# A transformer stack on 8 cores: a turned softmax matrix, ScalarE's order, and stacked odd query rows

## The chip, the cores and the metric

The kernel runs on the 8 cores of one Trainium2 chip, each with a slice of the batch (8 of 64 sequences of 32 tokens, so 256 rows of 256 numbers). The metric is the device time of the slowest core, in microseconds (us).

## The reference, cut to what matters

Twelve residual layers: four times cross attention, self attention (or a linear form of it) and a feed-forward part. They are called L0x, L0a, L0f, L1x, ... L3f. Two of them matter here.

```
L3_xattn (and L0_xattn), 16 heads of 16, 32 query rows, 32 of the 64-wide context rows are seen (causal):
  qp = q @ Wq.T;  k, v = split(latent_kv @ Wkv_expand.T)
  attn = softmax(causal(qh @ kh.T / 4));  out = (attn @ vh) @ Wout.T

L2_xattn, 16 heads, K = 128, D_C = 64, D_CQ = 192, R = 64:
  q_big  = (hidden_q @ Wq.T per head) @ w_kc_q        # [.., 192]
  q_r    = q_big @ W_qr ;  k_r = kv_rope @ W_kr       # [.., 64]
  scores = q_r @ k_r.T
```

In L2_xattn no nonlinear step lies between the weights, so the kernel multiplies Wq, w_kc_q, W_qr and W_kr into one 256x64 matrix a head, and w_kc_kv with Wo into another. The inner width 192 of w_kc_q and W_qr is 128 + 64: the "64 odd query rows".

## The kernel before, in words

`build` makes four levels with a barrier of all engines between them (`between_levels`): level 0 is L0x, L0a, L0f and the turning of the rows for L1x; level 1 L1x, L1a, L1f; level 2 L2x, L2a, L2f; level 3 L3x, L3a, L3f and the store. Each engine runs its own instructions in the order written, and semaphores tie them. A level's blocks follow one another through the semaphore of the block before (`level.done`).

**Attention of 16 heads (`small_attention_block`, line 271)** serves L0x, L0a and L3x. A core's 256 rows are TILES = 2 tiles of P = 128 rows, each 4 sequences (BT) of S = 32. The keys are spread block-diagonally (`kbd`), so that one matmul gives the scores of 8 heads of a sequence: `p_s[t]` is 128 rows by 16 heads by 32 keys (line 416). VectorE subtracts the maximum (`shift`), ScalarE takes the exponential (line 521), VectorE sums, inverts and multiplies (`probabilities`, lines 586 to 590), and then turns the shares: four STREAM_TRANSPOSE (line 597), one a sequence, write 32x32 blocks into `pbd[t]`, which is block-diagonal over the sequences and was zeroed by GpSimd (`Diagonals`, line 233). `mix(t)` (line 430) multiplies: 16 matmuls with 32 stationary columns and 128 moving ones. `mixed(t)` copies to `oT` (line 502), `way_out(t)` multiplies by Wo (line 438), `add(t)` adds to x (line 603). The values are made by `values()` (TensorE line 387, ScalarE line 517) after both scores. VectorE does shift 0, shift 1, probabilities 0, probabilities 1, `aside`, add 0, add 1.

For L3x GpSimd zeroes two `v2` of 128x512 and two `pbd` of 128x2048 at the end of its work in level 2.

**The products of weights (`LatentProducts`, line 2172)** fill level 0. They are a list of 49 steps, each on one of two PSUM banks: TensorE makes a step, ScalarE copies it out (`kept`), and step n waits for the copy of step n-2. The first 16 (way1, keys: four groups g of four heads) are for L1x, one is a mean for L0f, and the last 32 are eight groups of two heads for L2x in the order head(g-1), query(g), row(g-1), way2(g). `query` multiplies W_qr by W_kr for a pair of heads (lines 2316 and 2317), into `wr`; `head` multiplies w_kc_q by that (lines 2325 and 2326) into `w1`; `row` multiplies Wq by that (line 2335). Weights come in two slots by DMAs that SyncE's queue (groups 0, 1) and ScalarE's queue (the others) issue; ScalarE issues that of group g+2 right after its copy that ends the use of a part (in the first groups all three parts after the last keys).

Where the steps run is written by hand. TensorE and ScalarE call `filler.pe` and `filler.act` at places of the other blocks, with counts from `FILLS = {"L0x": (0, 5, 0, 3, 0, 1, 1), "L0a": (0, 9, 1, 1, 1, 0, 2)}` and, in L0f, (0, 1, 3, 3, 2, 6). `rows_ahead_block` runs what is left. In the attention ScalarE did exp 0, exp 1, values, then all of fill 1 (5 steps in L0x, 9 in L0a), then `mixed(0)`.

## Time and profile before

| what | value |
|---|---|
| three runs | 602.64, 607.22, 609.16 us; median 607.22 us |
| the profiled execution | 603.15 us |
| its span on the slowest core (core 4) | 601.4 us; the other cores 573.1 to 595.6 us |
| outside the span | 1.75 us |
| TensorE busy | 508.9 us, 85% |
| VectorE, ScalarE, GpSimd busy | 332.5, 191.0, 135.9 us |

The profile is of one execution. A row of a timeline is: start in us, duration in us, engine, line, operation, output and inputs, shapes, count, and in brackets how long the engine had been idle and what released it. A f32 matmul leaves two records, so x8 are four matmuls. PE is TensorE's matmul, PEld its weight load, DVE is VectorE, ACT ScalarE, POOL GpSimd, ACTq ScalarE's DMA queue.

### The profile page before, as it was taken

The numbers are of one execution on the slowest core, as the hardware profiler recorded it, in microseconds if no ns is written. First come the engines' busy times: TensorE is split into PE (matmuls) and PEld (weight loads), VectorE is DVE, ScalarE is ACT, GpSimd is POOL, SyncE is SP. The second block draws the span as 40 slices with busy tenths as digits, with TensorE's granted clock in tenths as the row PEclk, the third lists the DMA queues.
The fourth block names the chain that finished last, engine by engine and source line by source line (L and its number), as shares of the span: only waits on it lengthen the run. The fifth ranks groups of instructions, "written<-read, shape, count | busy, mean of one in ns | idle before, by whom it ended". The sixth has DMA issues, their size and how long they took to land. (4 is left out here: it accounts for less than half of the span.)

```text
span 601.4 us, 7993 instructions; the slowest of 8 cores (573.1 to 601.4 us)
## 1 busy us (share of the span) xinstructions
PE 508.9 (85%) x3027; PEld 364.6 (61%) x3028; DVE 332.5 (55%) x736; ACT 191.0 (32%) x503; POOL 135.9 (23%) x117
## 2 busy tenths in 40 slices
PE   2768879999998989988997778999998999766863
PEld 1445656777765666586665456666786787543632
DVE  2766932212447754760673538784759784256535
ACT  2323333322216542452252114672010421041133
POOL 3500001003950002020002000002658069800003
PEclk9987776657999999999997898899999997976757
DMA  8995534417700006000000008962213000000000
GB/s 227 321 297 183 152 102 136 123 31 266 325 1 0 1 19 267 1 1 0 1 1 0 1 0 225 408 252 71 83 71 141 2 1 1 0 0 1 1 0 18
DMA packets 17582, 56.08 MB, mean 93 GB/s; under 512 B 4144, under 2 KB 7888, under 8 KB 15112
## 3 DMA queue, kind: packets, MB, share of 16 engines
q1 hardware_dynamic: 12648, 44.69, 21.3%
q10 hardware_dynamic: 4896, 10.89, 6.1%
q8 instruction: 24, 0.39, 0.3%
q14 instruction: 14, 0.11, 0.1%
HBM read 55.31 MB, written 0.26 MB: 92 GB/s over the span
## 5 line engine op out<-in xcount | busy, mean ns | idle before, releaser
L2756 DVE TENSOR_TENSOR L2a_t<-L2a_p_p,L2a_rope 64x512 f32<-64x512 f32 (+1 forms) x48 | 33.1, 690 | 14.1 <-PE L2a_p_p L2632 13.1
L2571 POOL TENSOR_TENSOR L2a_qk<-L2a_t 128x512 f32<-128x512 f32 x16 | 21.0, 1310 | 68.2 <-DVE L2a_t L2756 68.2
L2112 DVE TENSOR_TENSOR L1x_qr<-L1x_p_s,L1x_tabQ 128x256 f32<-128x256 f32 x32 | 12.1, 420 | 30.5 <-PE L1x_p_s L1938 30.5
L2895 POOL TENSOR_TENSOR L1a_og<-L1a_og,L1a_row 128x512 f32<-128x512 f32 x8 | 8.1, 1039 | 78.8 <-DVE L1a_row L3186 78.8
L126 ACT ACTIVATE rstd<-row_moments,eps 128x2 f32<-128x2 f32 (+1 forms) x12 | 3.5, 296 | 53.9 <-DVE row_moments L121 53.9
L1634 POOL TENSOR_TENSOR L3f_sum<-L3f_act,L3f_powers 128x512 f32<-128x512 bf16 x4 | 5.7, 1435 | 65.7 <-DVE L3f_powers L1716 65.7
L2708 ACT COPY L2a_v<-L2a_p_p 128x512 f32<-128x512 f32 x8 | 4.7, 586 | 46.9 <-PE L2a_p_p L2649 46.9
L3036 PE MATMUL L1a_p_f<-L1a_out_wo,L1a_oT 128*128 128x256 f32 x64 | 17.5, 434 | 2.4 <-ACT L1a_oT L3095 2.4
L2071 ACT ACTIVATE L2x_pr<-L2x_p_s,L2x_st 128x257 f32<-128x257 f32 x32 | 14.9, 472 | 10.4 <-DVE L2x_st L2129 10.3
L2071 ACT ACTIVATE L1x_pr<-L1x_p_s,L1x_st 128x257 f32<-128x257 f32 x32 | 14.9, 473 | 8.7 <-DVE L1x_st L2129 8.7
L1938 PE MATMUL L1x_p_s<-L1x_hk,L1x_wc 128*128 128x256 f32 x64 | 17.4, 397 | 0.0
L2887 POOL TENSOR_SCALAR L1a_out_wo<-L1a_out_wo,L1a_gn 128x4096 f32<-128x4096 f32 x1 | 3.7, 3678 | 60.2 <-DMA L1a_out_wo<-in_L1a_wo 60.2
L3036 PEld LDWEIGHTS L1a_p_f<-L1a_out_wo,L1a_oT 128*128 128x128 f32 x64 | 13.7, 219 | 5.7 <-issue 2.5
L2129 DVE TENSOR_REDUCE L1x_st<-L1x_p_s 128x1 f32<-128x257 f32 x32 | 12.0, 419 | 7.5 <-PE L1x_p_s L1998 7.0
L1799 POOL TENSOR_TENSOR kvT<-kvT,kv_tabT 128x1028 f32<-128x1028 f32 x2 | 4.4, 2182 | 50.2 <-DMA kv_turned_cols<-in_ctxT 50.2
L2671 PE MATMUL L2a_p_f<-L2a_wo,L2a_oT 128*128 128x256 f32 x64 | 14.3, 382 | 1.0 <-DVE x_rows L2801 1.0
L2129 DVE TENSOR_REDUCE L2x_st<-L2x_p_s 128x1 f32<-128x257 f32 x32 | 12.0, 417 | 5.2 <-PE L2x_p_s L1998 4.7
L2671 PEld LDWEIGHTS L2a_p_f<-L2a_wo,L2a_oT 128*128 128x128 f32 x64 | 12.0, 190 | 3.5 <-DVE x_rows L2801 1.2
L1938 PEld LDWEIGHTS L1x_p_s<-L1x_hk,L1x_wc 128*128 128x128 f32 x64 | 12.7, 199 | 2.2 <-issue 0.4
L1578 POOL TENSOR_TENSOR L2f_qu<-L2f_qu,L2f_qd 128x512 f32<-128x512 f32 x4 | 9.0, 2276 | 19.4 <-DVE L2f_qd L1569 19.4
L2335 PE MATMUL prep_bank<-L1xw_w,L1xw_slot 128*128 128x64 f32 x64 | 13.4, 380 | 0.0
L1998 PE MATMUL L2x_p_s<-kvT,L2x_qT 64*128 64x257 f32 x64 | 12.1, 446 | 1.6 <-ACT L2x_pr L2071 1.1
(540 smaller groups left out, 1329.2 us busy)
## 6 DMA issues: line engine op xcount, KB each, us to landing
L1xw_slot<-in_L2x_joins ACTq DMA_DIRECT2D x16, 256.0 KB, 3.4
L1xw_slot<-in_L2x_joins ACTq DMA_DIRECT2D x8, 480.0 KB, 4.3
L1x_wq<-in_L1x_wq SPq DMA_DIRECT2D x1, 2048.0 KB, 13.2
L1x_wc<-in_L1x_wc SPq DMA_DIRECT2D x1, 2048.0 KB, 23.4
L1a_wqk<-in_L1a_wqk SPq DMA_DIRECT2D x1, 2048.0 KB, 10.8
L1a_wv<-in_L1a_wv SPq DMA_DIRECT2D x1, 2048.0 KB, 17.9
L1a_wg<-in_L1a_wg SPq DMA_DIRECT2D x1, 2048.0 KB, 21.2
L1a_out_wo<-in_L1a_wo SPq DMA_DIRECT2D x1, 2048.0 KB, 9.2
```

The source lines that it names most:

```text
L1578: self.nc.gpsimd.tensor_tensor(self.raw[n][:, r], self.raw[n][:, r], self.powers[n][:, r], ALU.add).then_inc(self.added[n], 1)
L1938: last = nc.tensor.matmul(bank_of_big(h)[:, j * ROWS:(j + 1) * ROWS], wc[:, h, j * P:(j + 1) * P], hk[h % 2][:, :], start=True, stop=True)
L1998: nc.tensor.matmul(score_bank(g)[:, 0:KEYS], qT[r, t, b, 4 * u:4 * u + 4, :].rearrange("p a n -> p (a n)"), kvT[t][r, b, :], start=True, s ...
L2071: nc.scalar.activation(pr[g % PR][:, :], score_bank(g)[:, 0:KEYS], ACT.Exp, bias=st[:, 0, g:g + 1], accum_out=st[:, 1, g:g + 1]).then_inc( ...
L2112: last = nc.vector.tensor_tensor(out[:, 0:2, t, :], a[:, 0:1, t, :].to_broadcast([P, 2, P]), tabQ[:, 0:2, :], ALU.mult)
L2129: nc.vector.tensor_reduce(st[:, 0, g:g + 1], score_bank(g)[:, 0:KEYS], AX.X, ALU.max, negate=True).then_inc(maxed, 1)
L2335: last = self.nc.tensor.matmul(bank[:, (2 * c + e) * KV:(2 * c + e + 1) * KV], wq[:, e * D + c * P:e * D + (c + 1) * P], self.w1[:, e, :], ...
L2571: nc.gpsimd.tensor_tensor(qk[:, f // N, G * (f % N):G * (f % N) + G, :], t1[m % 2][:, :, :], t2[m % 2][:, :, :], ALU.add).then_inc(qk_read ...
L2671: last = nc.tensor.matmul(p_f[:, 0:D], oT[:, h, :], wo[:, h, :], start=(h == 0), stop=(h == H - 1))
L2756: nc.vector.tensor_tensor(out[r, :, :], bank(use_of_group(m))[src, :, :], rope[src, tab:tab + 1, :].to_broadcast([rows, G, P]), ALU.mult). ...
L2895: nc.gpsimd.tensor_tensor(o, o, row[:, 5, G * n:G * n + G].unsqueeze(2).to_broadcast([P, G, V]), ALU.mult).then_inc(fin_ready, 1)
L3036: last = nc.tensor.matmul(p_f[:, 0:D], oT[:, h, :], wo[:, h, :], start=(h == 0), stop=(h == H - 1))
```

## The change

Three parts. (1) In L3x alone (`fours=True`) the softmax shares of four heads are turned at once by TensorE: `turn_shares` does four 128x128 transposes a tile into the bank of the scores, ScalarE keeps them (`keep_shares`, 128x512), and `mix_fours` does 16 matmuls with 128 rows of contraction (4 heads by 32 keys), 64 stationary and 32 moving columns. The values lie block-diagonally over the four heads (`v4`, zeroed by GpSimd: two of 128x1024), so they are made by 32 small matmuls (64 rows, 32 stationary and 64 moving columns) ahead of score 0, and kept by 8 copies of 32 partitions x 256. VectorE's 8 STREAM_TRANSPOSE go, and `v2` and `pbd` with them. (2) In L0x and L0a ScalarE does values and the first two filler steps (FIRST = 2) between exp 0 and exp 1. (3) In the L2x steps, W_qr's 64 odd rows of two heads lie on a block diagonal of 128 x 128, so `query` is two matmuls of the same form and one copy; w_kc_q's 64 odd columns of two heads are stacked on 128 partitions, so `head` is one matmul of 128 moving columns for both heads and two of 64. The load of a group is 64 columns wider in part 0 and 128 columns narrower in part 1.

```diff
 class Diagonals
-        self.v2, self.pbd = two("v2", [P, H // 2, 2, 2, 16]), two("pbd", [P, H, P])
+        if fours:
+            self.v4, self.pT = two("v4", [P, BT, H // 4, 4, 16]), two("pT", [P, H // 4, P])
+        else:
+            self.v2, self.pbd = two("v2", [P, H // 2, 2, 2, 16]), two("pbd", [P, H, P])
...
-            for buffer in (*self.v2, *self.pbd):
+            for buffer in (*self.v2, *self.pbd, *self.v4):
 small_attention_block, TensorE
+            def values_of_fours():
+                for t in range(TILES):
+                    for b in range(BT):
+                        for k in range(KC):
...
+                            for g in range(4):
+                                last = nc.tensor.matmul(
+                                    p_v[S * g:S * g + S, t * D + 64 * b:t * D + 64 * b + 64], rows,
+                                    wv[:, k, :].rearrange("p (j g n) -> p j g n", j=H // 4, g=4)[:, :, g, :],
+                                    start=(k == 0), stop=(k == KC - 1))
+            def turn_shares(t):
+                pe.wait_ge(scaled, t + 1)
+                for j in range(H // 4):
+                    last = nc.tensor.transpose(p_T[t][:, j * P:(j + 1) * P],
+                                               s[t][:, 4 * j:4 * j + 4, :].rearrange("p a n -> p (a n)"), ident[:, :])
+            def mix_fours(t):
+                pe.wait_ge(pT_ready, t + 1)
...
+                        last = nc.tensor.matmul(p_o[t][64 * e:64 * e + 64, c * P + S * b:c * P + S * b + S],
+                                                v4[t][:, b, j, :, :].rearrange("p a n -> p (a n)"),
+                                                pT[t][:, j, S * b:S * b + S], start=True, stop=True)
...
+            if v4 and on_pe:
+                values_of_fours()
             score(0)
             score(1)
-            values()
...
             fill(1)
-            mix(0)
+            if v4:
+                turn_shares(0)
+                mix_fours(0)
+            else:
+                mix(0)
             fill(2)
+            if v4:
+                turn_shares(1)
             way_out(0)
             fill(3)
-            mix(1)
+            if v4:
+                mix_fours(1)
+            else:
+                mix(1)
 ScalarE
+            if v4 and on_pe:
+                values_of_fours()
             for t in range(TILES):
                 act.wait_ge(shifted, t + 1)
                 nc.scalar.activation(s[t][:, :, :], s[t][:, :, :], ACT.Exp).then_inc(exped, 1)
-            values()
-            fill(1)
+                if t == 0 and not v4:
+                    values()
+                if t == 0 and filler:
+                    filler.act(act, FIRST)
+            if filler:
+                filler.act(act, FILL[1] - FIRST)
+            if v4:
+                keep_shares(0)
             mixed(0)
-            fill(2, 3)
+            if v4:
+                fill(2)
+                keep_shares(1)
+                fill(3)
+            else:
+                fill(2, 3)
 VectorE, probabilities(t), after the shares are scaled
+                if v4:
+                    return
 LatentProducts
-                nc.scalar.copy(self.wr[:, 0, :], bank[:, 0:2 * KV]).then_inc(kept, 1)
-                nc.scalar.copy(self.wr[0:KV, 1, :], bank[0:KV, 2 * KV:4 * KV]).then_inc(kept, 1)
+                nc.scalar.copy(self.wr[:, :, :].rearrange("p c n -> p (c n)"), bank[:, 0:4 * KV]).then_inc(kept, 1)
 to_query
-        self.nc.tensor.matmul(bank[:, 0:2 * KV], wqr[:, 0:P], wkr, start=True, stop=True)
-        return self.nc.tensor.matmul(bank[0:KV, 2 * KV:4 * KV], wqr[:, P:QD], wkr, start=True, stop=True)
+        for c in range(2):
+            last = self.nc.tensor.matmul(bank[:, 2 * c * KV:2 * (c + 1) * KV], wqr[:, c * P:(c + 1) * P], wkr,
+                                         start=True, stop=True)
 to_head
+        self.nc.tensor.matmul(bank[:, 0:2 * KV], rest, self.wr[:, 1, :], start=True, stop=False, skip_group_check=True)
         for e in range(2):
             one = slice(e * KV, (e + 1) * KV)
-            self.nc.tensor.matmul(bank[:, one], wc[:, e * KD:(e + 1) * KD], self.wr[:, 0, one], start=True, stop=False)
-            last = self.nc.tensor.matmul(bank[:, one], rest[:, e * KD:(e + 1) * KD], self.wr[0:KV, 1, one],
-                                         start=False, stop=True)
+            last = self.nc.tensor.matmul(bank[:, one], wc[:, e * KD:(e + 1) * KD], self.wr[:, 0, one],
+                                         start=False, stop=e == 1, skip_group_check=True)
```

## Rows read from the trace of the kernel before

**Rows 1.** the view of the cores: span and mean granted TensorE clock

```profile
core 4: 601.4 us, clock 0.877
core 5: 573.1 us, clock 0.924
```

**Rows 2.** timeline of the slowest core, TensorE at its lower clock

```profile
98.13 0.69 PE L2325 MATMUL prep_bank<-L1xw_wr,L1xw_slot 128*128 128x64 f32 x2
...
100.60 2.07 PE L826 MATMUL L0f_p_y<-L0f_had,L0f_hT 128*128 128x128 f32 x8
...
103.32 0.63 PE L2316 MATMUL prep_bank<-L1xw_slot 128*128 128x128 f32 x2
...
104.50 1.97 PE L2335 MATMUL prep_bank<-L1xw_w,L1xw_slot 128*128 128x64 f32 x8
```

**Rows 3.** the same timeline, TensorE at its full clock

```profile
75.58 1.10 PE L2335 MATMUL prep_bank<-L1xw_w,L1xw_slot 128*128 128x64 f32 x8
...
109.30 0.33 PE L2325 MATMUL prep_bank<-L1xw_wr,L1xw_slot 128*128 128x64 f32 x2
...
110.65 0.49 PE L2316 MATMUL prep_bank<-L1xw_slot 128*128 128x128 f32 x2
```

**Rows 4.** the page: issues of DMAs, KB each, us to landing

```profile
L1xw_slot<-in_L2x_joins ACTq DMA_DIRECT2D x8, 480.0 KB, 4.3
```

**Rows 5.** the waits from 64 to 138 us: us in total, times, longest

```profile
DVE x_rows L988 <- PE L0f_p_y L843: 11.7, 2, 10.7
```

**Rows 6.** timeline of the slowest core, end of L0x

```profile
27.83 1.30 ACTq L2228 DMA_DIRECT2D L1xw_slot<-in_L1x_joins  x3
...
38.70 0.43 DVE L605 BATCH_NORM_STATS2 stats<-x_rows 128x6 f32<-128x256 f32 x1
...
40.43 0.65 PE L2291 MATMUL prep_bank<-L1xw_slot 128*64 128x256 f32 x4 [2.23 <-DMA L1xw_slot<-in_L1x_joins]
...
41.39 0.30 ACT L126 ACTIVATE rstd<-row_moments,eps 128x2 f32<-128x2 f32 x1
```

**Rows 7.** timeline of the slowest core, L0a

```profile
60.29 0.63 ACT L521 ACTIVATE L0a_s<-L0a_s 128x512 f32<-128x512 f32 x1 [2.15 <-DVE L0a_s L581]
...
61.69 1.65 PE L2301 MATMUL prep_bank<-L1xw_slot 128*128 128x128 f32 x6 [2.13 <-ACT L0f_wmean L2262]
...
77.64 0.42 DVE L603 TENSOR_TENSOR x_rows<-x_rows,L0a_p_v 128x256 f32<-128x256 f32 x1 [2.62 <-PE L0a_p_v L438]
```

**Rows 8.** timeline of core 5, L0x

```profile
25.16 1.12 PE L2291 MATMUL prep_bank<-L1xw_slot 128*64 128x256 f32 x4 [2.78 <-DMA L1xw_slot<-in_L1x_joins]
...
27.32 2.90 DVE L597 STREAM_TRANSPOSE L0x_pbd<-L0x_s 32x512 f32<-32x512 f32 x4
```

**Rows 9.** timeline of the slowest core, level 2 to 3

```profile
520.65 3.57 POOL L233 MEMSET L3x_pbd<- 128x2048 f32 x2
...
521.30 0.43 DVE L1150 BATCH_NORM_STATS2 stats<-x_rows 128x6 f32<-128x256 f32 x1
...
524.99 0.25 DVE L121 BATCH_NORM_AGGREGATE row_moments<-stats 128x2 f32<-128x6 f32 x2 [3.27 <-PEq L3279]
```

**Rows 10.** the same timeline, attention L3x

```profile
534.28 1.98 PE L416 MATMUL L3x_p_s<-L3x_kbd,L3x_qT 128*32 128x256 f32 x32 [0.69 <-ACT L3x_qT L483]
...
539.85 2.90 DVE L597 STREAM_TRANSPOSE L3x_pbd<-L3x_s 32x512 f32<-32x512 f32 x4
...
542.81 1.96 PE L430 MATMUL L3x_p_q<-L3x_pbd,L3x_v 128*32 128x128 f32 x32 [5.50 <-DVE L3x_pbd L597]
...
549.96 1.13 PE L438 MATMUL L3x_p_v<-L3x_wo,L3x_oT 128*128 128x256 f32 x4 [0.52 <-ACT L3x_oT L502]
```

**Rows 11.** timeline of the slowest core, prices of small operations

```profile
49.90 0.49 PE L398 MATMUL L0a_p_k<-L0a_s,L0a_sixteens 128*32 128x32 f32 x32
...
528.29 1.11 PE L370 MATMUL L3x_p_t<-ident,L3x_xn 128*128 128x128 f32 x4
...
529.44 0.59 ACT L477 COPY L3x_xT<-L3x_p_t 128x512 f32<-128x512 f32 x1 [0.46 <-PE L3x_p_t L370]
```

More of the change, by code:

```diff
@@ L217, with __init__ @@
 class Diagonals:
-    ZEROED = 4
-    def __init__(self, nc, stack, level, tag, side="left"):
+    def __init__(self, nc, stack, level, tag, side="left", fours=False):
         def two(name, shape):
             return [stack.enter_context(nc.sbuf_tensor(f"{tag}_{name}{j}", shape, F32, side=side)) for j in range(2)]
-        self.v2, self.pbd = two("v2", [P, H // 2, 2, 2, 16]), two("pbd", [P, H, P])
+        self.v2, self.pbd, self.v4, self.pT = [], [], [], []
+        if fours:
+            self.v4, self.pT = two("v4", [P, BT, H // 4, 4, 16]), two("pT", [P, H // 4, P])
+        else:
+            self.v2, self.pbd = two("v2", [P, H // 2, 2, 2, 16]), two("pbd", [P, H, P])
         self.zeroed = level.sem(f"{tag}_zeroed")
+        self.ZEROED = len(self.v2 + self.pbd + self.v4)
         @level.block.gpsimd
         def _(pool):
-            for buffer in (*self.v2, *self.pbd):
+            for buffer in (*self.v2, *self.pbd, *self.v4):
                 nc.gpsimd.memset(buffer[:], 0.0).then_inc(self.zeroed, 1)
@@ L291, in small_attention_block @@
         FILL = FILLS.get(tag)
+        FIRST = 2
         def two(name, shape):
@@ L319, in small_attention_block @@
         p_s = [L.ps(f"p_s{t}", [P, H, S]) for t in range(TILES)]
+        p_T = [b[:, :, :].rearrange("p h n -> p (h n)") for b in p_s]
         p_n = p_k[:, 0:TILES * (S + 1)].rearrange("p (t n) -> p t n", t=TILES)
@@ L380, in _ @@
             project(p_q, wq, DC, lambda k: xT[:, k, :], q_psum)
+            def values_of_fours():
+                for t in range(TILES):
+                    for b in range(BT):
+                        for k in range(KC):
+                            at = slice(t * P + S * b, t * P + S * b + S)
+                            rows = cT[:, t, S * b:S * b + S] if cross else xT[:, k, at]
+                            for g in range(4):
[3 more added lines that the diff above has]
+                                    start=(k == 0), stop=(k == KC - 1))
+                last.then_inc(v_psum, 1)
+            def turn_shares(t):
[3 more added lines that the diff above has]
+                                               s[t][:, 4 * j:4 * j + 4, :].rearrange("p a n -> p (a n)"), ident[:, :])
+                last.then_inc(pT_psum, 1)
+            def mix_fours(t):
+                pe.wait_ge(pT_ready, t + 1)
+                if t == 0:
+                    pe.wait_ge(v_ready, 4 * TILES)
+                for b in range(BT):
+                    for j in range(H // 4):
+                        c, e = j // 2, j % 2
+                        last = nc.tensor.matmul(p_o[t][64 * e:64 * e + 64, c * P + S * b:c * P + S * b + S],
+                                                v4[t][:, b, j, :, :].rearrange("p a n -> p (a n)"),
+                                                pT[t][:, j, S * b:S * b + S], start=True, stop=True)
+                last.then_inc(o_psum, 1)
             def values():
@@ L507, in mixed, with values_of_fours, keep_shares @@
                                              bias=bv[:, c:c + 1]).then_inc(oT_ready, 1)
+            def values_of_fours():
+                act.wait_ge(v_psum, 1)
+                if zeroed:
+                    act.wait_ge(zeroed, scratch.ZEROED)
+                for t in range(TILES):
+                    bank = p_v[:, t * D:t * D + D].rearrange("p (b j n) -> p b j n", b=BT, n=16)
+                    for g in range(4):
+                        r = slice(S * g, S * g + S)
+                        nc.scalar.copy(v4[t][r, :, :, g, :], bank[r, :, :, :]).then_inc(v_ready, 1)
+            def keep_shares(t):
+                act.wait_ge(pT_psum, t + 1)
+                nc.scalar.copy(pT[t][:, :, :].rearrange("p j n -> p (j n)"), p_T[t]).then_inc(pT_ready, 1)
             def values():
@@ L2213 @@
     LAST = {"way2": (0,), "head": (1,), "row": (2,)}
-    COPIES = {"query": 2}
     def kept_after(self, n):
-        return sum(self.COPIES.get(kind, 1) for kind, _, _ in self.steps[:n + 1])
+        return n + 1
     def arrivals(self, g, part):
@@ L3388, in build @@
                 lora_ffn_block(nc, env, level, "L2f", lora, fp8)
-                diagonals = Diagonals(nc, late, level, "L3x", side="right")
+                diagonals = Diagonals(nc, late, level, "L3x", side="right", fours=True)
             between_levels(level)
@@ L3468, in on_diagonal @@
         return [np.block([[w[h], none], [none, w[h + 1]]]) for h in heads[::2]]
-    def padded(w, heads):
-        return [np.concatenate([w[h], np.zeros((P - w.shape[1], w.shape[2]), w.dtype)]) for h in heads]
     loads = []
```

17 lines of the change are left out of this document (12 added, 5 removed).

## The prediction

> **What bounds the kernel now.** I read the page's first part, then the cores, the 40 slices, the waits and the timeline. The chain of waits follows only the last level, so it could not be used for level 0. The cores differ with TensorE's granted clock: the slowest has 0.877 and 601.4 us, core 5 has 0.924 and 573.1 us [rows 1]. The same four matmuls take 1.97 us at one place and 1.10 at another [rows 2, 3]: these are the two levels of the clock (1.2 and 2.4 GHz), and every price of TensorE has two values.
>
> Each part of the change lies in another stage, with another thing that ends it.
>
> L0f on the slowest core, from about 92 us to the end of level 0 at 137, is set by TensorE's own filler steps. VectorE waits 11.7 us for the two last matmul groups of L0f [rows 5], while TensorE is packed with products. There the work that TensorE loses is time.
>
> The end of L0x on that core is set by a DMA: a filler step waits for slot 0's second load, issued at 27.83, until 40.43. ScalarE has to copy that step out before the logarithm of L0a's row moments, which starts at 41.39 although the statistics ended at 39.13 and their aggregation takes some 0.5 us more [rows 6].
>
> L0a is set by VectorE, nearly without a gap, up to its last add, which waits 2.62 us for TensorE [rows 7]. TensorE is late because it sat 2.13 us for the copy of the mean step, which ScalarE did only after exp 1 [rows 7].
>
> The barrier before level 3 is set by GpSimd's zeroing: it ends at 524.22, VectorE's last work at 521.73, and level 3 starts at 524.99 [rows 9].
>
> In L3x VectorE turns the shares, 2.90 us a tile, and TensorE sits idle 5.50 us before it mixes [rows 10].
>
> **The change part by part**, on the slowest core of the profiled execution.
>
> *Head and query steps.* A head is four matmuls now, alternately with 128 and 64 rows of contraction. They take 100.60 - 98.13 = 2.47 us at the lower clock, 110.65 - 109.30 = 1.35 at the full one [rows 2, 3]. Four matmuls of one form (the row step) take 1.97 and 1.10, of which some 0.2 is the tail of the last; so one costs 0.44 or 0.22 [rows 2, 3]. A head of three such costs 1.32 or 0.66: it saves 1.15 or 0.7. A query takes 104.50 - 103.32 = 1.18 at the lower clock and becomes 2 x 0.44 = 0.88; it saves 0.3, and I take 0.2 at the full clock. In the stretch that TensorE bounds I count six heads (four at the lower clock) and five queries (three): 4 x 1.15 + 2 x 0.7 + 3 x 0.3 + 2 x 0.2 = 7.3 us. The other two heads and three queries lie in L0a, where they count below, or beside L0f's first chain, where VectorE sets the pace, and are worth nothing. If only the count of matmuls mattered (three for four), the heads would save 4 x 0.6 + 2 x 0.34 = 3.1 us and the queries nothing: that is the low end. The high end is 8.5, if the query gains as much as a whole matmul. I take 7.3, as all the new matmuls have the row step's form. The Trainium skill, TensorEngine Tiling (Array Packing), Key Properties, says that a change of tiling mode drains TensorE. By it the extra time of today's head is the alternation, and all of it goes; without it only the count would count. The rows of the head beside those of the row step bear this out (0.62 against 0.49 us a matmul). ScalarE has one copy less in a query, which hides in its idle time. The load's wider part 0 (480 to 512 KB) lands in about 4.3 us [rows 4], under the five steps that lie between its issue and its first use.
>
> *ScalarE's order, L0x.* TensorE's third and fourth step waited for copies that stood behind exp 1. Now these come about 2 us earlier, and with them the copy that issues slot 0's second load. The load competes with SyncE's big ones, so I let it land as much earlier as it is issued, and L0a starts when its moments are ready, about 39.7 instead of 41.39: 1.7 us. Ends: 0 (the load lands when it did, as on a core where the first load is late anyway) and 2.2. The mix is not earlier, since VectorE's transposes end it.
>
> *ScalarE's order, L0a.* TensorE had the values, the mean and way1 done by 61.69 - 2.13 = 59.56, so the first copies fit ahead of exp 1 at 60.29. TensorE goes on about 1.9 us earlier than 61.69 [rows 7]; with the shorter head in this stage it has 2.6 us or more in hand. The 2.62 us for which VectorE's last add waited are the most that can be won, since VectorE's chain stands behind it. The next slot's load ends part of it. I take 2.0, with ends 0 and 2.6.
>
> *The barrier.* The zeroing falls from 1.0 + 3.57 us to two of half a `pbd` each, about 1.9 us, so GpSimd ends at 521.6. VectorE's 521.73 is then the last, and with the 0.8 to 1.0 that the barrier takes after it, level 3 starts at about 522.7: 2.3 us. On a core where GpSimd was early this is nothing; ends 0 and 2.4.
>
> *L3x.* Score 0 gets 32 small matmuls ahead of it. They fit partly in the 0.69 us in which TensorE waits for ScalarE's qT [rows 10]. Sixteen matmuls (32 records) with 32 moving columns take 0.49 us [rows 11], so 32 with 64 columns take about 1.1, and score 0 starts 0.4 later (at the lower clock 1.1 later). ScalarE's eight copies, about 2.2 us, end as shift 0 does. VectorE's first scaled shares come at 539.85 + 0.4 = 540.2 and, three operations (1.7 us) later, the second at 541.9; today the second are turned only at 539.85 + 2 x 2.90 + 1.7 = 547.4 [rows 10]. From 540.2, at the lower clock: four transposes 1.11, the copy of 128x512 0.59 [rows 11], mix 1.0 (half of today's 1.96, as the moving columns are a quarter and only two instead of four tiles run side by side), transposes of tile 1 0.9, way_out 0 1.9, mix 1 1.0, the copy 0.45. The last way_out starts at about 547.1 instead of 549.96 and takes 2.07 instead of 1.13, since today's ran at the full clock [rows 10]: 1.9 us are won. If all of it ran at the full clock it would be 5.3; with late values and ScalarE's copies in the way 0.8. I take 1.9, since TensorE idles 3 us ahead of it and today came back from such a gap at the lower clock.
>
> The rule against this part is in the Trainium skill, TensorEngine Tiling (Array Packing), Instruction Overhead: about 60 cycles for each matmul, however few columns. By it the values would take 64 records x 25 ns = 1.6 us, an estimate, and L3x would win 0.7 less; the row with 32 records in 0.49 us speaks against it.
>
> *Sum:* 7.3 + 1.7 + 2.0 + 2.3 + 1.9 = 15.2 us. The profiled execution took 603.15, so it becomes 588.0. It was 4.1 below the median 607.22; for the median that is **592.0 us**.
>
> **The rivals.**
>
> *The clock takes it back* (0.14). A TensorE with less to do in L0a and L3x may be granted the lower clock over more of L0f. A group of four steps is then 1.32 + 0.88 + 1.97 and about 1.1 for way2, so 5.3 us instead of half; two groups more at the lower clock cost 5.3: 597.3 us. For it: the cores differ by 28 us with hardly another cause [rows 1]. Against it: the slowest core is at the lower clock for most of this stretch already.
>
> *The slot loads take the place of the products* (0.08). At the full clock a group becomes 2.7 us, and a load needs about 4.3 [rows 4]. If TensorE waits for every group, the 7.3 is lost: 599.3 us. Against it: two slots, and L0f's own matmuls between the steps.
>
> *Several terms at their low ends* (0.05): 3.1 + 0 + 0 + 1.4 + 0.8 = 5.3 us, 601.9.
>
> *ScalarE held by slot 0's first load* (0.03), the other side. In the new order exp 1 of L0x waits for two filler steps, so for that load. On core 5 it arrived only at 25.16 [rows 8]. The two steps would then end at 25.16 + 1.12 + 1.65 = 27.9 [rows 7, 8], the copy at 28.4 and exp 1, of 0.63, at 29.0; VectorE wants it after its transposes, at 30.22 [rows 8]: 1.2 us of cover. Each further us of the load costs one. It turns the sign when the load is over 15.2 + 1.2 = 16.4 us later than on core 5. With 18 it gives 608.8 us.
>
> **How the numbers follow.** The forecast has 0.70, with 586 to 598 as its own range. With the high ends the sum is 21 us (586); the runs before spread by 3 us to each side of their middle. The range is 584 to 602 us. A measurement tells about 1% (6 us) from no change. Faster by over 1% (under 601.2): 0.87; within 1%: 0.10; slower: 0.03.
>
> **What would show it.** Right: a head step without 64 rows of contraction, in about 1.3 or 0.7 us; the mean's copy ahead of exp 1, and VectorE's last add of L0a waiting under 1 us; L0a's logarithm 0.3 us after the aggregation; about 1 us from VectorE's last statistics to level 3; mixing in L3x from about 3 us after the first scaled shares. Wrong: TensorE waiting for slot loads in L0f; exp 1 late in L0x with VectorE idle before its sum; a lower mean clock on the slowest core; score 0 of L3x over 1 us later after qT.

## The result and the profile after

The changed kernel takes 0.949 of the time of the one before (95% interval 0.937 to 0.961): 573.39 and 572.59 us, against a median of 604.93 us for the one before beside it. In two later sessions it gave 0.958 (0.951 to 0.965) and 0.952 (0.943 to 0.961). The forecast was 592.0 us, with 584 to 602 as its range. So the sign was right and the size was off by half: about 30 us went, and 15.2 were foreseen. Other executions of the changed kernel took 590.81, 613.23 and 644.11 us with the cores of one die or both at a lower granted clock (down to 0.763); every kernel here has such slow executions, the ratios leave them out, and the profiles of e2 (622.03 us) and e4 (590.15 us) below are of slow ones.

The cores view of the profiled execution (573.39 us), with [rows 1] to compare:

```profile
core 0: 569.3 us, clock 0.918
core 1: 568.4 us, clock 0.914
core 2: 564.8 us, clock 0.929
core 3: 566.6 us, clock 0.923
core 4: 562.5 us, clock 0.935
core 5: 571.2 us, clock 0.927
core 6: 562.9 us, clock 0.935
core 7: 564.8 us, clock 0.935
```

The spread over the cores fell from 28 us to 9, and the lowest clock rose from 0.877 to 0.914. This is more than less work: the clock is part of the result. The slowest cores show where. Each stage is taken from the first record of its normalized rows (`L0f_xn` and so on) to that of the next stage. From core 4 before to core 5 after the differences are:

| stretch | before, core 4 | after, core 5 | won |
|---|---|---|---|
| start and L0x | 42.0 | 45.0 | -3.0 |
| L0a | 37.6 | 34.3 | 3.3 |
| L0f with the end of the products | 52.8 | 34.2 | 18.6 |
| L1x rows ahead, level 1 up to L1a | 92.7 | 87.8 | 4.9 |
| L1a | 110.4 | 110.2 | 0.2 |
| L1f to the barrier before level 3 | 190.3 | 187.7 | 2.6 |
| L3x | 27.4 | 23.7 | 3.7 |
| the rest | 48.2 | 48.3 | -0.1 |

Together 30.2, the difference of the two spans. Over 60% of it lies in L0f. The windows view of that stretch on three cores (columns: length; busy us and count of PE, PEld, DVE, ACT, POOL; granted clock; DMA share; GB/s). Before, on core 4 and core 0:

```profile
79.60:132.40 52.80, 45.74 (x200) 33.61 (x200) 13.90 (x44) 16.89 (x49) 3.85 (x6) 0.62 0.33 97
...
82.40:127.40 45.00, 39.28 (x203) 28.76 (x202) 13.96 (x45) 16.83 (x49) 3.85 (x6) 0.73 0.37 114
```

After, on core 5 and core 0:

```profile
79.30:113.50 34.20, 26.59 (x192) 21.15 (x192) 13.82 (x44) 16.41 (x45) 3.86 (x6) 0.90 0.46 145
...
78.60:115.60 37.00, 30.42 (x192) 24.17 (x192) 13.80 (x45) 16.33 (x44) 3.86 (x6) 0.77 0.41 134
```

The reader compares the counts with the clock. TensorE lost 8 to 11 records of 200, yet a third of the slowest core's time and a sixth of core 0's went. Before, seven cores were granted 0.62 to 0.73 here and took 45 to 53 us. The eighth, core 5, had 0.91 and took 38.7. After, all have 0.77 to 0.90 and take 34.0 to 37.1. Core 5, with about the same clock before and after (0.91 and 0.90), won 4.5 us: that is what the steps themselves are worth near the full clock.

The head and the query step on core 0 after, lower clock:

```profile
92.68 0.80 PE L2409 MATMUL prep_bank<-L1xw_wr,L1xw_slot 128*128 128x128 f32 x2 [0.56 <-ACT L2x_wm L2359]
93.27 0.96 PE L2412 MATMUL prep_bank<-L1xw_wr,L1xw_slot 128*128 128x64 f32 x4
94.01 1.17 PE L2400 MATMUL prep_bank<-L1xw_slot 128*128 128x128 f32 x4
94.97 1.06 PE L903 MATMUL L0f_p_hT<-ident,L0f_b 128*128 128x128 f32 x4
```

From start to start a head takes 94.01 - 92.68 = 1.33 us (forecast 1.32, before 2.47 [rows 2]) and a query 0.96 (forecast 0.88, before 1.18). At the full clock on core 5 they are 0.67 and 0.44 to 0.5.

L0a on core 5, beside [rows 7] and [rows 6]:

```profile
44.20 0.25 DVE L121 BATCH_NORM_AGGREGATE row_moments<-stats 128x2 f32<-128x6 f32 x2 [0.24 <-DVE stats L690]
44.48 0.30 ACT L126 ACTIVATE rstd<-row_moments,eps 128x2 f32<-128x2 f32 x1 [0.44 <-DVE row_moments L121]
...
61.13 0.19 ACT L2346 COPY L0f_wmean<-prep_bank 128x2 f32<-128x2 f32 x1
...
61.38 0.94 PE L2384 MATMUL prep_bank<-L1xw_slot 128*128 128x128 f32 x6 [1.00 <-ACT L0f_wmean L2346]
...
62.75 0.63 ACT L592 ACTIVATE L0a_s<-L0a_s 128x512 f32<-128x512 f32 x1 [1.15 <-DVE L0a_s L664]
...
77.41 0.40 DVE L688 TENSOR_TENSOR x_rows<-x_rows,L0a_p_v 128x256 f32<-128x256 f32 x1
```

The mean is copied ahead of exp 1, TensorE waits 1.00 us for it and not 2.13, the logarithm starts 0.28 us after the aggregation, and the last add has no wait in brackets where it had 2.62. These are signs that the prediction named.

The barrier before level 3 and L3x on core 5, beside [rows 9] and [rows 10]:

```profile
495.41 1.84 POOL L237 MEMSET L3x_v<- 128x1024 f32 x2
...
496.95 0.43 DVE L1235 BATCH_NORM_STATS2 stats<-x_rows 128x6 f32<-128x256 f32 x1
...
498.33 0.25 DVE L121 BATCH_NORM_AGGREGATE row_moments<-stats 128x2 f32<-128x6 f32 x2 [0.95 <-PEq L3365]
...
503.67 1.10 PE L398 MATMUL L3x_p_v<-L3x_wv,L3x_cT 64*32 64x64 f32 x64
504.00 0.58 ACT L538 ACTIVATE L3x_qT<-L3x_p_q 128x512 f32<-128x512 f32 x1
504.70 1.97 PE L457 MATMUL L3x_p_s<-L3x_kbd,L3x_qT 128*32 128x256 f32 x32
504.83 3.08 ACT L573 COPY L3x_v<-L3x_p_v 32x256 f32<-32x256 f32 x8 [0.26 <-PE L3x_p_v L398]
...
510.35 0.66 PE L407 MATMUL L3x_p_s<-ident,L3x_s 128*128 128x128 f32 x4 [3.69 <-DVE L3x_s L673]
511.68 1.79 PEld L418 LDWEIGHTS L3x_p_q<-L3x_pT,L3x_v 128*64 128x64 f32 x32 [0.91 <-ACT L3x_pT L577]
511.68 1.92 PE L418 MATMUL L3x_p_q<-L3x_pT,L3x_v 128*64 128x32 f32 x32 [0.67 <-ACT L3x_pT L577]
...
518.68 2.08 PE L479 MATMUL L3x_p_v<-L3x_wo,L3x_oT 128*128 128x256 f32 x4 [0.47 <-ACT L3x_oT L557]
```

GpSimd ends at 497.25, VectorE at 497.38, and level 3 starts 0.95 us behind that, as forecast. The 64 records of the values take 1.10 us (forecast 1.1). The Trainium skill, TensorEngine Tiling (Array Packing), Instruction Overhead, has about 60 cycles for each matmul: an estimate of 1.6 us if each of the 64 records counts, and of 0.8 if the 32 matmuls do. The trace lies between, so it speaks against the first count alone. Two prices were wrong. `mix_fours` takes 1.92 us and not 1.0: its weight loads (1.79 us for 32) fill nearly all of it, so its few moving columns bought nothing. ScalarE's eight copies take 3.08 us and not 2.2.

### The profile page after: what moved, and what is told of

The parts are those of the page before. It is cut to its first block and busy times, and to the rows that moved or that the text cites. A ratio compares the mean times of both kernels' runs of the same rounds, so it can differ in the third digit from the quotient of the medians.

```text
span 571.2 us, 8086 instructions; the slowest of 8 cores (562.5 to 571.2 us)
## 1 busy us (share of the span) xinstructions
PE 479.0 (84%) x3080; PEld 345.1 (60%) x3080; DVE 327.6 (57%) x728; ACT 193.5 (34%) x501; POOL 133.2 (23%) x115
## 5 line engine op out<-in xcount | busy, mean ns | idle before, releaser
L3226 DVE RECIPROCAL L1a_rc<-L1a_p 128x512 f32<-128x512 f32 x4 | 13.1, 3320 | 0.0
```

Source lines behind the costliest of these rows:

```text
L3226: nc.vector.reciprocal(rc[:, 8 * n:8 * n + 8, :].rearrange(flat), bank(C + n)[:, :]).then_inc(rc_ready, 1)
```

## The experiments

Each was timed against the kernel before in the same session. "L0f" is the stretch of the table above in the profiled execution, as a mean over the eight cores with their mean granted clock. A single core moves by up to 5 us from one profile of the changed kernel to the next, so means and medians over cores are compared. The changed kernel was timed in the sessions of e9 to e12 and e16 to e18, and not in those of e1 to e8 and e13 to e15.

| kernel | ratio to before (95%) | L0f, us | clock | rows ahead to L1a, us |
|---|---|---|---|---|
| before | 1 | 45.5 | 0.73 | 89.7 |
| changed, three profiles, 24 cores | 0.949, 0.958, 0.952 | 35.8 | 0.83 | 88.0 |
| e1 products alone | 0.977 (0.953 to 1.001) | 35.7 | 0.83 | 88.0 |
| e2 order alone | 1.011 (0.995 to 1.026) | 47.5 | 0.70 | 90.2 |
| e3 L3x alone | 0.993 (0.972 to 1.015) | 44.9 | 0.74 | 90.0 |
| e4 form alone | 0.984 (0.957 to 1.011) | 41.0 | 0.76 | 89.0 |
| e5 changed + dense work | 0.966 (0.961 to 0.971) | 36.7 | 0.86 | 88.3 |
| e6 changed + thin work | 0.984 (0.979 to 0.988) | 40.9 | 0.76 | 90.7 |
| e7 before + dense work | 1.006 (1.001 to 1.011) | 48.5 | 0.74 | 89.0 |
| e8 changed, steps into the gap | 0.963 (0.958 to 0.969) | 34.0 | 0.86 | 89.2 |
| e10 changed, unread matmuls in L0f's waits | 0.954 (0.941 to 0.966) | 34.8 | 0.95 | 88.0 |
| e11 changed, unread matmuls in L3x | 0.961 (0.953 to 0.968) | 36.8 | 0.79 | 87.8 |
| e12 before, e10's matmuls | 1.007 (1.002 to 1.012) | 48.9 | 0.76 | 91.3 |
| e13, e16 changed, head of four | 0.969, 0.948 | 37.7 | 0.80 | 88.0 |
| e14 steps and unread matmuls | 0.967 (0.957 to 0.977) | 35.0 | 0.90 | 88.2 |
| e15, e18 as e14 and one at the end | 0.960, 0.944 | 35.1 | 0.89 | 88.3 |

**One part at a time.**

```diff
e1: Diagonals, small_attention_block and the order as before; LatentProducts as changed
e2: FIRST = 2 and ScalarE's loop as changed; all else as before
e3: fours=True for L3x; ScalarE's values and fill(1) after both exps as before; products as before
```

e1: 

> The kernel before with the L2x product steps of the change alone (three matmuls a head, two of one form and one copy a query; ScalarE's order and L3x as before). Theory A, the forecast's sum with the clock left alone: 7.3 us of products and up to 1.4 in L0a, so a ratio of 0.985 to 0.988 (595 to 598 us), and the granted clock in the stretch of L0f stays between 0.62 and 0.73 on seven cores. Theory B, the alternating head steps held the clock down: L0f's stretch is granted 0.85 to 0.90 on most cores and shrinks by 8 to 18 us on them; ratio 0.960 to 0.970, most of the whole change. Theory C, the clock comes from TensorE being called earlier (ScalarE's order): ratio 0.985 to 0.99 as in A.

e2: 

> The kernel before with ScalarE's order alone (in L0x and L0a values and two filler steps between exp 0 and exp 1). Theory A: 1.7 + 2.0 = 3.7 us, less what the longer head step leaves of it, ratio 0.993 to 0.997; the clock in L0f's stretch as before. Theory B (the head steps hold the clock down): the same, 0.993 to 0.997. Theory C (the order brings the clock): L0f's stretch at 0.80 or more on most cores and a ratio of 0.97 to 0.98.

e3: 

> The kernel before with L3x's change alone (TensorE turns the shares of four heads, values ahead of the scores, GpSimd zeroes less). Forecast of its terms: barrier 2.3 and L3x 1.9 us, so 4.2 us, ratio 0.993. With the sizes read in the changed kernel (the second mixing 1.9 us and not 1.0, but the stretch of L3x shorter by 1 to 4 us on every core): 3 to 6 us, ratio 0.990 to 0.995. Level 0 must be as before in every theory: L0f's stretch at the lower clock on seven cores.

The windows of L0f in e1, cores 4 and 1:

```profile
78.40:115.50 37.10, 30.50 (x192) 24.25 (x192) 13.83 (x44) 16.36 (x44) 3.88 (x6) 0.77 0.45 133
...
75.30:109.40 34.10, 26.59 (x192) 21.15 (x192) 13.81 (x44) 16.30 (x43) 3.86 (x6) 0.90 0.46 145
```

The products alone bring the clock and the short stretch on all eight cores (34.1 to 37.1 us, at 0.77 to 0.90). Their median core wins 9.3 us in L0f, 1.9 in L0a and 1.4 behind the barrier to level 1, 12.6 in all. That is theory B in the broad sense, though only three cores have the 0.85 to 0.90 that it forecast for most, and the whole time (0.977, interval 0.953 to 1.001) is too wide to tell A from B. A fell by the clock. C fell too: the order alone left the clock at 0.53 to 0.91, and its ratio is 1.011 (0.995 to 1.026) where C wanted 0.97 to 0.98. The order's own gain is seen only where it belongs: L0a from 35.9 to 33.6 us (median core), 2.3 for a forecast of 2.0. In L0x it is 0.5 at most (34.5 to 34.0, and the cores spread over 8 us), where 1.7 was forecast. In L0a the products alone also give 1.9, and both together 1.6 to 2.3, so the two share one wait: VectorE's last add waits for TensorE on seven cores before (0.42 to 2.62 us), on one in e1 (0.73), on two in e2 (1.81, 2.21) and on none in the changed kernel. The whole kernel shows nothing of the order's gain (1.011 for 0.993 to 0.997). In e2's profiled execution three cores took 53 to 56 us in L0f; what made them so is not known. e3 gives L3x 22.0 us for 26.1 (4.1, forecast 1.9) and the barrier's stretch 187.1 for 188.6 (1.5, forecast 2.3). Level 0 stays as it was, as each theory wanted. Its whole time (0.993, interval 0.972 to 1.015) drowns in the clock.

**The form of the head.** The odd part over 128 rows, half of them zero:

```diff
-        wc, rest = slot[:, at:at + 2 * KD], slot[0:KV, at + 2 * KD:at + 4 * KD]
+        wc, rest = slot[:, at:at + 2 * KD], slot[:, at + 2 * KD:at + 4 * KD]
...
-            last = self.nc.tensor.matmul(bank[:, one], rest[:, e * KD:(e + 1) * KD], self.wr[0:KV, 1, one],
+            last = self.nc.tensor.matmul(bank[:, one], rest[:, e * KD:(e + 1) * KD], self.wr[:, 1, one],
```

> The kernel before, but the odd part of a head step contracts over 128 rows, the upper 64 of which are zero (GpSimd zeroes the buffer once); still four matmuls a head, same output. If the extra time of a head is the alternation of 128 and 64 rows: a head step takes 1.97 or 1.10 us like the row step instead of 2.47 or 1.35, 2.0 to 3.5 us of eight heads, ratio 0.994 to 0.997 with the clock left alone (theory A). Theory B in the sharp form (the change of form holds the clock down): L0f's stretch at 0.85 or more on most cores, ratio 0.965 to 0.975. Theory B in the broad form (the amount of work in the head, not its form, decides): clock as before, ratio near 0.995. If the row count has no price, the head stays at 2.47 or 1.35 and the ratio is 1.00.

A timeline of its core 1 at the full clock:

```profile
109.93 0.43 PE L2333 MATMUL prep_bank<-L1xw_wr,L1xw_slot 128*128 128x64 f32 x2
110.20 0.39 PE L2334 MATMUL prep_bank<-L1xw_wr,L1xw_slot 128*128 128x64 f32 x2
110.42 0.39 PE L2333 MATMUL prep_bank<-L1xw_wr,L1xw_slot 128*128 128x64 f32 x2
110.64 0.39 PE L2334 MATMUL prep_bank<-L1xw_wr,L1xw_slot 128*128 128x64 f32 x2
110.87 0.44 PE L2324 MATMUL prep_bank<-L1xw_slot 128*128 128x128 f32 x2
```

Four matmuls start 0.22 to 0.27 us apart: 0.94 us a head, where the alternating head took 1.35 [rows 3]. So the alternation cost 0.1 us a matmul at the full clock, with as many matmuls and the same columns. By this, what the Trainium skill, TensorEngine Tiling (Array Packing), Key Properties, says (a change of tiling mode drains TensorE) agrees with the trace: a head paid for its alternation, as the forecast's middle term has it, and the low end (only the count) fell. The median stretch goes from 45.4 to 42.1 us, as theory A and broad B say; six of eight cores stay at 0.69 to 0.75. The alternation by itself is not what holds the clock down.

**Dense or thin.** Two new theories. D: a stream without thin stretches brings the clock back; W: the less work, the sooner. Both kernels add 16 matmuls:

```diff
e5, e7: second_way
-        for e in range(2):
+        for e in (0, 1, 0, 1):
e6: to_row, for the first of the two chunks of each head
-                                             wq[...], self.w1[:, e, :],
+                                             wq[...], self.w1[:, e, part],      part = columns 0 to 31, then 32 to 63
```

e5: 

> The changed kernel, with the two 256-column matmuls of each L2x way2 step done twice (16 more matmuls, same output, no more copies or loads). In L0f and behind it six groups get 0.55 us more at the full clock or 1.1 at the lower one. In the kernel before a core's stretch of L0f took 45 us with a clock of 0.70 to 0.73; with the change 34 to 37 us with 0.77 to 0.90. Theory D (what the clock needs is densely streamed columns; sparse product steps kept it down): the clock in L0f stays at 0.77 to 0.90, the stretch grows by about 3 us, ratio to the kernel before 0.955 to 0.965. Theory W (the less TensorE has to do in L0f, the sooner the clock is back): the clock falls to about 0.70 to 0.75 on most cores, the stretch takes 43 us or more, ratio 0.975 to 0.985.

e6: 

> The changed kernel, with two of the four matmuls of each row step split into two of 32 moving columns (16 more matmuls in all, not one more column, same output). A row step becomes 1.6 us for 1.1 at the full clock, 2.9 for 2.0 at the lower: six groups, 3 us or 6. So it adds about what the other kernel with doubled way2 steps adds in time, but thins the stream of columns. Theory D: the clock in L0f falls back to about 0.70 to 0.73 on most cores as before the change, the stretch takes 42 to 46 us, ratio 0.975 to 0.985. Theory W: the same as with the doubled way2 steps, since the time added is the same. If the clock stays at 0.77 to 0.90 in both, neither holds.

e7: 

> The kernel before, with the two 256-column matmuls of each L2x way2 step done twice, and nothing of the change. Theory D: added work brings the full clock back sooner: L0f's stretch is granted 0.80 to 0.90 on most cores for 0.70 to 0.73, and takes 41 to 43 us for 45, although it has 3.3 us more of work at the full clock; ratio 0.985 to 0.995, faster with more work. Theory W, and the clock left alone: the stretch takes 49 to 52 us, ratio 1.008 to 1.015, slower.

The windows of L0f, core 1 of e5:

```profile
76.70:114.00 37.30, 31.70 (x216) 24.45 (x216) 13.81 (x45) 16.45 (x44) 3.86 (x6) 0.82 0.44 133
```

and core 1 of e6:

```profile
76.90:119.30 42.40, 36.19 (x216) 29.53 (x216) 13.83 (x45) 16.52 (x44) 3.86 (x6) 0.72 0.37 117
```

The counts are equal (216 records, 24 more than in the changed kernel), the clock is not. With wide matmuls added, no core falls under 0.82, and the stretch grows by 0.9 us, though six groups have 3.3 us more work (forecast: 3). With narrow ones, five of eight cores are at 0.72 and the stretch grows by 5.1. W is out, D holds in the changed kernel. It does not hold in the kernel before: e7 has 0.74 for 0.73 where D wanted 0.80 to 0.90, its stretch takes 48.5 us where D wanted 41 to 43, and the whole is 0.6% slower. Dense work in between does not make up for the old steps.

**What makes the clock fall.** In all eight cores of the changed kernel it falls from 1.00 to 0.50 within some 4 us of L0f's start, where TensorE waits for its first rows.

```diff
e8: FILLS, L0a
-(0, 9, 1, 1, 1, 0, 2)
+(0, 9, 1, 1, 1, 2, 2)
e10 (on the changed kernel), e12 (on the one before): ternary_ffn_block
+            busy(2)
             both(transpose)
             both(hadamard1)
+            busy(2)       # each: matmul(p_h[:, :], ident[:, :], W["wd"][:, 0:F], start=True, stop=True)
```

e8: 

> The changed kernel, with two more product steps in the 3.1 us in which TensorE waits at the end of L0a for L0f's first rows (counts (0, 9, 1, 1, 1, 2, 2) for (0, 9, 1, 1, 1, 0, 2)); they go from the end of level 0. ScalarE copies them out ahead of L0f's row scale. If the clock falls at L0f's start because of this gap (each of the eight cores falls there), it stays up on some cores: L0f's stretch 30 to 33 us for 34 to 37, ratio 0.94 to 0.945 for 0.949. If the gap is only the place where work is free: 1.5 us won (two steps at the full clock), ratio 0.947. If the slot loads are not there yet, TensorE comes to L0f's transposes late: 0 to 1 us lost.

e10: 

> The changed kernel, with four added matmuls of TensorE that nobody reads (128x128 stationary, 512 moving columns), two while it waits for L0f's first rows and two ahead of the first levels, into the bank that L0f's hidden rows use later. They are 0.85 us each at the full clock (1.7 at the lower), and the two waits are 2.0 and 1.8 us. Theory D (the clock falls at L0f's start since TensorE is starved there, and comes back with dense work): on most cores the lower clock in L0f goes or is shorter; L0f's stretch is granted 0.90 to 1.0 and takes 31 to 34 us for 34 to 37; 1 to 3 us off the kernel, ratio to the changed kernel 0.995 to 0.998. If idle time has no part in it: clock as in the changed kernel, the stretch the same or up to 2 us longer where the added matmuls run at the lower clock.

e12: 

> The kernel before, with the same four unread matmuls at L0f's start, and nothing of the change. Theory D: without the starved stretch ahead the clock stays up or is back sooner, also over the old product steps: L0f's stretch goes from 45 us at 0.70 to 0.73 to about 38 to 41 us at 0.85 to 0.95 on most cores, ratio 0.98 to 0.99. If the old steps by themselves hold the clock down: 44 to 47 us at 0.70 to 0.75, ratio 1.00.

The windows of e10, core 4:

```profile
77.70:85.00 7.30, 4.92 (x18) 2.64 (x17) 4.18 (x17) 1.55 (x5) 1.04 (x2) 0.85 0.29 99
85.00:95.00 10.00, 8.37 (x54) 5.54 (x53) 2.05 (x6) 5.87 (x15) 2.82 (x4) 0.94 0.28 77
95.00:105.00 10.00, 9.03 (x76) 7.71 (x76) 6.41 (x18) 5.27 (x13) 0.00 (x0) 1.00 0.68 220
105.00:112.60 7.60, 6.86 (x57) 5.52 (x55) 1.16 (x4) 3.73 (x13) 0.00 (x0) 1.00 0.50 166
```

and of e12, core 7:

```profile
76.10:85.00 8.90, 6.53 (x29) 3.57 (x30) 4.72 (x18) 2.59 (x9) 1.04 (x2) 1.00 0.28 85
85.00:95.00 10.00, 8.37 (x43) 6.20 (x43) 1.52 (x4) 4.92 (x13) 2.81 (x4) 0.76 0.34 103
95.00:105.00 10.00, 10.00 (x41) 7.51 (x37) 2.79 (x8) 2.04 (x7) 0.00 (x0) 0.50 0.38 102
105.00:115.00 10.00, 9.32 (x46) 7.39 (x46) 3.70 (x10) 3.49 (x9) 0.00 (x0) 0.67 0.47 131
115.00:125.00 10.00, 9.32 (x38) 6.74 (x37) 1.16 (x4) 2.28 (x7) 0.00 (x0) 0.50 0.34 99
125.00:129.80 4.80, 4.80 (x20) 3.25 (x19) 0.00 (x0) 1.55 (x6) 0.00 (x0) 0.50 0.00 0
```

The same added matmuls act differently. In the changed kernel they keep the clock at 0.91 to 1.0 on every core, so its fall does come from the waits. In the kernel before they help four cores (43 to 45 us at 0.85 to 0.88) and leave four at 51 to 56 us: core 7 starts L0f at the full clock and falls to 0.50 among the old steps, although TensorE is busy 84 to 100% of the time by the profile, which models the ends of matmuls. The first head of each, e10's core 4 and e12's core 7, comes behind the same waits:

```profile
91.64 0.49 PE L2415 MATMUL prep_bank<-L1xw_wr,L1xw_slot 128*128 128x128 f32 x2 [1.03 <-ACT L2x_wm L2365]
...
88.95 0.43 PE L2331 MATMUL prep_bank<-L1xw_wr,L1xw_slot 128*128 128x64 f32 x2 [1.03 <-ACT L2x_wm L2282]
```

Both cores waited 1.03 us ahead of it, 0.60 and 0.61 some 2 us earlier, and were busy 8.37 of the 10 us from 85 to 95. Then e10 keeps 1.00 and e12 falls. So on half of the cores the old steps lose a clock that had been full, where the new ones keep it. The expected 38 to 41 us of e12 missed. The gain of e10 is small (0.995 of the changed kernel in the same session, intervals overlap), as the added matmuls cost some 1 us where the clock was well (34.9 us at 0.95, beside 34.15 at 0.90 in the changed kernel). e8 wins 1.8 us in L0f by moving real work there and gives 1.2 back: seven cores now lose the clock at the start of level 1 (89.4 us for 87.7). Its clock in L0f is 0.76 to 0.90, no higher than in the changed kernel's best cores, and its ratio 0.963 for an expected 0.94 to 0.947: filling the first wait alone did not keep the clock up. The stretch missed the expected 30 to 33 us on most cores (33.0 to 36.8).

**Other places.**

```diff
e11: L3x, ahead of turn_shares(0), twice
+                    nc.tensor.matmul(p_t[:, :], ident[:, :], wo[:, :, :].rearrange("p c n -> p (c n)"), start=True, stop=True)
e13: to_head, odd part for each head apart, both ahead of the even parts; e16: each ahead of its own even part
-        self.nc.tensor.matmul(bank[:, 0:2 * KV], rest, self.wr[:, 1, :], start=True, ...)
+            self.nc.tensor.matmul(bank[:, one], rest, self.wr[:, 1, one], start=True, ...)
e14: e8, and e10's second busy(2); e15, e18: e14 and one unread matmul after TensorE's last product step
```

e9, the changed kernel as a measure: 

> The changed kernel itself, as the measure for the three kernels beside it. Every theory: 572 to 577 us for its fast runs, L0f's stretch at 0.77 to 0.90.

It took 573.7 to 578.6 us in five executions, and one core had 0.70 in L0f (39.4 us).

e11: 

> The changed kernel, with two added matmuls that nobody reads (128x128 stationary, 512 moving columns) in L3x between the scores and the turning of the shares, where TensorE idles 3.7 us on core 5. 1.7 us at the full clock, 3.4 at the lower, so they fit. Theory D: the turning, both mixings and both ways out run at the full clock (0.66, 1.1 and 1.1 us for 1.1, 1.9 and 1.9), and L3x shrinks by 2 to 4 us on most cores. If it takes more than this to bring the clock back: L3x as it was, 22 to 24 us.

L3x took 21.4 to 23.7 us, as without them, so the shorter L3x missed. The two matmuls ran 0.99 us each at the full clock, and so did the turning behind them (0.66 us), but on core 1 `mix_fours` took 1.92 again: the clock fell all the same.

e13: 

> The changed kernel, with the head step's odd part as two matmuls of 64 moving columns for one of 128: four matmuls of one form a head, as many as before the change, no more columns (8 more matmuls in all). It adds 0.1 to 0.2 us a head at the full clock, 0.3 to 0.4 at the lower, 1 to 2 us in L0f. Theory D: thinner by half as much as with the split row steps, so the clock in L0f lies between 0.72 and 0.85 and the stretch takes 37 to 42 us, more than the sum of the added matmuls says; ratio 0.963 to 0.972. If the fourth matmul is only its own time: clock as in the changed kernel, stretch 36 to 38 us, ratio 0.955 to 0.962.

e16: 

> As e13_head_of_four, but the four matmuls of a head step in the old order (odd part and even part of one head, then of the other), so that the output is the reference's. The earlier kernel dropped a part of the product and took 574.8 to 581.9 us, L0f 35.3 to 41.2 us with the clock at 0.70 to 0.90. Theory D: the same spread again, 35 to 42 us, on average 2 us over the changed kernel's and more than the 1 to 1.5 us of the added matmuls. If the earlier spread was chance: 34 to 38 us as in the changed kernel.

In e13 a part of the sum is missing from the head products (the output is off by a relative 0.12); the instructions are the same in number and size. Together they have 37.7 us in L0f at 0.80, 2.0 over the changed kernel, and six heads by 0.27 us (0.94 - 0.67) are 1.6. So the fourth matmul costs about its own time, and that it costs the clock more was not shown. It leaves a question: e4 also has four matmuls of one form a head and stays at 41.0 us. It differs from e16 in the query step, with its 64-column second matmul and second copy, in the widths of the loads, and in ScalarE's order. The order hardly matters for the clock, as e1 has the old order and the changed kernel's 0.83. Which of the others brings the clock was not tested apart, so e1 shows that the new product steps do it, and not which property of them.

e14: 

> The changed kernel, with two more product steps at the end of L0a (in the first wait of L0f) and two unread matmuls of 512 moving columns in the second wait (ahead of the first levels). Theory D: the clock does not fall at L0f's start on most cores, 0.95 to 1.0, and the stretch takes 31 to 33 us for 33.2 with the two steps alone and 34 to 37 in the changed kernel; L1x's start then falls or not with its own short wait (0 or 1.7 us). Ratio 0.945 to 0.955. If the added matmuls only take TensorE's time: 34 us or more.

e15: 

> As the kernel with two more steps and two unread matmuls, and one more unread matmul after TensorE's last product step, ahead of the barrier to level 1, where TensorE waited 1.2 us and seven of eight cores lost the full clock at L1x's start (89.4 us for 87.7). If the short wait is what drops it: 87.7 to 88 us on most cores for 89.4, so 1.4 us better than without the matmul, at a cost of 0 to 0.4 us for the barrier. If not: 89.4 as it was, and 0 to 0.4 us slower.

e17, the changed kernel again: 

> The changed kernel once more, beside the one with the filled waits. 572 to 578 us, L0f 34 to 37 us on most cores, some over that.

e18: 

> e15_gap_busy_end once more on the same chip as the changed kernel. If filling the waits is worth what the stretches say (L0f 34.7 for 36, L1x and L1a's start 88.3 for 87.7): 570 to 575 us, ratio to the changed kernel 0.995 to 0.998, and less spread. If the first runs were luck: the same as the changed kernel.

e14 did not reach 31 to 33 us in L0f, nor a ratio of 0.945 to 0.955; it has a better clock than the changed kernel (0.90 for 0.83) and pays for it with its unread matmuls. e15's last matmul keeps the stretch to L1a at 88.3 on all cores in two profiles, where 87.7 to 88 were expected. Without it e14 has 87.8 on six cores and 89.2 and 89.4 on two, so the matmul makes them even and wins nothing in the mean (88.3 for 88.2). e17's profiled execution took 581.74 us, over its 572 to 578, as one core spent 194.2 us from L1f to level 3; another execution took 573.80. e15 took 570.1 to 574.8 us in all six runs, and in the later session 0.944 of the kernel before where the changed kernel had 0.952. The fastest runs are 569.98 and 570.14 us against 572.59. That points to some 3 us, but the intervals overlap (0.938 to 0.951 and 0.943 to 0.961), so it is not shown.

## Why the prediction missed

The step that failed is the assumption that the clock pattern stays. The forecast priced six heads and five queries at the clock that the slowest core had, put the clock's own share in the sum at nothing, and named the clock only as a rival that takes the gain back (0.14). It went the other way: on the slowest core L0f won 18.6 us where the sum had 7.3, at a granted clock of 0.90 for 0.62, and e1 shows that the products alone do this. By the forecast's own steps, on the median core (the products from e1, the order from e2, the barrier and L3x from e3):

| step | forecast | measured |
|---|---|---|
| products in L0f | 7.3 | 9.3 alone (4.5 on core 5 at one clock) |
| behind it, level 1's start | 0 | 1.4, clock |
| ScalarE's order, L0x | 1.7 | 0.5, within the spread |
| ScalarE's order, L0a | 2.0 | 2.3 alone, 1.6 to 2.3 with the products |
| barrier before level 3 | 2.3 | 1.5 |
| L3x | 1.9 | 4.1; 0.7 on core 5 at 0.78 and 0.76 |
| behind L3x | 0 | 1.3, and 2.5 in e3; clock |
| the slowest core's own loss | 0 | some 9 |

The head and the query steps were right to 0.1 us at both clocks. By their measured prices the forecast's own count of them gives 4 x 1.14 + 2 x 0.68 + 3 x 0.22 + 2 x 0.2 = 7.0 us (the last price is the forecast's). So some 11.6 of the slowest core's 18.6 us are clock, and of the median core's 9.3 between 2.3 (if the steps were worth 7.0 there too) and 4.8 (if 4.5). The last line is the metric: it takes the slowest of eight cores, and before there was nearly always one with a second or longer stretch at the lower clock (52.8 us in L0f, 92.7 behind it). The changed kernel took away most of these. The median stretches, start and end with them, add up to 586.8 us before and 565.4 after, 21.4 less, and the slowest core won 30.2. [rows 1] held the warning: a kernel whose cores differ by 28 us through the clock alone has that much to win as well as to lose, and a forecast that changes TensorE's work there must price both directions.

L3x was over-sized in its own terms and under-sized in all, again by the clock. On core 4 before, score 0 began 8.5 us behind L3x's rows and the last `way_out` 24.2 (534.28 and 549.96 [rows 10], the rows at 525.8); on core 5 after it is 5.5 and 19.5. So 3.0 of 4.7 us were won ahead of the scores, where the change only adds work: core 4 ran that part at 0.60, core 5 at 1.00. Behind score 0 the turned shares won 1.7 for a forecast of 2.9, with `mix_fours` at nearly twice its price, and the slower last `way_out` (2.08 for 1.13) takes 0.95 back, as foreseen. The barrier was sized for the slowest core's late GpSimd, where VectorE waited 3.27 us [rows 9]; five other cores waited 2.40 to 2.44 and two 0.95, and all wait 0.95 after. L0x's 1.7 rested on one core's late load. One sum of the prediction does not follow its own terms: with all terms at their low ends the barrier counts 1.4 us, where its own low end is 0, so that rival's time would be 603.3 us and not 601.9.

The rivals: the clock did not take the gain back but added to it; no wait for slot loads took the products' place (in L0f TensorE waited ahead of heads for ScalarE's copy, 0.56 us on core 0 and 1.02 on core 5); the low ends did not come together; and exp 1 of L0x kept VectorE waiting on no core, even where a filler step ahead of it had waited 3.44 us for its load (core 6).

## What to carry to other kernels

Where the profile's cores differ by the granted clock, split a forecast of TensorE's work into its time at one clock and what the clock may do, and let the second have both signs. Matmuls of few moving columns in filler work can cost more than their own time, since the clock may stay low over everything around them (5.1 us in L0f for 12 more of them here); 12 wide ones more cost 0.9 us. Alternating ones cost their own 0.1 us each at the full clock, and were not shown to hold the clock down. Compare means over cores and stretches, as the slowest core's time is too noisy for parts of 1%.

## What was not expected of the hardware

- Work added to TensorE made a stretch hardly longer or much longer by its form: 12 more matmuls of 256 moving columns in L0f cost 0.9 us (clock 0.86), and 12 more by splitting 12 of 64 columns into 24 of 32 cost 5.1 (0.76).
- TensorE can be busy for 10 us on end by the profile and be granted 0.50 (e12, core 7, 95 to 105 us).
- At the full clock, matmuls that alternate between 128 and 64 rows start 0.34 us apart (1.35 for four), those of one form 0.22 to 0.27 (e4), with the same columns.
- Few moving columns do not make a matmul short where its weight load is long: 32 records with 64 stationary and 32 moving columns take 1.92 us at the lower clock, 1.79 of it in weight loads, and 1.13 at the full one.
- Two matmuls that start accumulations on two halves of one bank, with the accumulating ones only after both, lost a part of the sum (e13, relative 0.12). In turn (e16) they did not. The Trainium skill, PSUM — Partial Sum Buffer, The four PSUM rules, says that a second starting matmul clears the first group's marks in the same bank; the two runs agree.
